# A vision tower's second stage: the second attention norm's factor from the first norm's variance, one wide product, and a new order of the loops

## The diff under test

Norm "4" no longer takes statistics. `x3` has mean 0 and variance v/(v + eps), with v the variance of norm "3"; GpSimd works the second factor out of v and the first factor, in two products, an addition and a power, before it writes `x3`. VectorE applies it in one product over 98x512 (the two copies of 4x64), without a subtraction. The orders of the four loops are changed, in part by rotation (a step at the end of a turn moves to the start of the next with its lag raised by one), in part truly: on GpSimd `base_attn` and `base_mlp` now stand ahead of the factors, the factor of norm "m" behind those of "5" and "6"; on TensorE `l3_w`, `l3_wi`, `l2_out` and `l3_in` shift by a place or more.

```diff
-LN = {"a": 3, "m": 4, "3": 3, "4": 3, "5": 3, "6": 3}
-POW = {n: 3 if n in POOL_NORMS else 2 for n in LN}
+LN = {"a": 3, "m": 4, "3": 3, "4": 1, "5": 3, "6": 3}
+POW = {"a": 2, "m": 3, "3": 3, "4": 4, "5": 2, "6": 2}
...
+            def rstd_twice(j):
+
+                rstd_pow(j, "3")
+                tt = nc.gpsimd.tensor_tensor
+                pool.wait_ge(S["pow_3"], POW["3"] * j + 2)
+                at_least(pool, S["ln_4"], LN["4"] * j)
+                at_least(pool, S["pow_4"], POW["4"] * j)
+                tt(ve["4"][:, :], mv["3"][:, :, 1], rstd["3"][:, :], ALU.mult).then_inc(S["pow_4"], 1)
+                pool.wait_ge(S["pow_4"], POW["4"] * j + 1)
+                tt(ve["4"][:, :], ve["4"][:, :], rstd["3"][:, :], ALU.mult).then_inc(S["pow_4"], 1)
+                pool.wait_ge(S["pow_4"], POW["4"] * j + 2)
+                tt(ve["4"][:, :], ve["4"][:, :], eps[:, :], ALU.add).then_inc(S["pow_4"], 1)
+                pool.wait_ge(S["pow_4"], POW["4"] * j + 3)
+                tt(rstd["4"][:, :], ve["4"][:, :], half[:, :], ALU.pow).then_inc(S["pow_4"], 1)
...
# GpSimd's loop
-                at(3, sum_experts, 1)
                 at(3, sum_experts, 2)
                 at(3, sum_experts, 3)
-                at(1, rstd_pow, "m")
-                at(6, base_ffn)
-                at(3, rstd_pow, "3")
+                at(4, base_attn)
+                at(5, base_mlp)
+                at(3, rstd_twice)
                 at(3, norm_apply, "3")
-                at(3, rstd_pow, "4")
                 at(4, rstd_pow, "5")
                 at(5, rstd_pow, "6")
-                at(4, base_mlp)
+                at(1, rstd_pow, "m")
                 at(1, norm_apply, "m")
+                at(2, sum_experts, 1)
                 at(6, route)
                 at(6, finish_pair)
-                at(3, base_attn)
+                at(5, base_ffn)
...
# VectorE
-                elif n == "4":
-                    ln_stats(n, j, lambda g: x3[:, g, :], "ln_3", LN["3"] * (j + 1))
...
                 if n == "4":
-                    ln_apply(n, j, lambda g: x3[:, g, :],
-                             lambda g: n3[:, g, 0:2 * C].rearrange("p (k c) -> p k c", k=2), "l1_g", j)
+
+                    dve.wait_ge(S["pow_4"], POW["4"] * (j + 1))
+                    dve.wait_ge(S["ln_3"], LN["3"] * (j + 1))
+                    at_least(dve, S["l1_g"], j)
+                    tt(n3[:, :, 0:2 * C].rearrange("p g (k c) -> p g k c", k=2),
+                       x3[:, :, :].unsqueeze(2).to_broadcast([CH, G, 2, C]),
+                       rstd["4"][:, :].unsqueeze(2).unsqueeze(3).to_broadcast([CH, G, 2, C]),
+                       ALU.mult).then_inc(S["ln_4"], 1)
...
# VectorE's loop
                 at(4, norm_stats, "6")
-                at(3, store_m)
-                at(2, norm_stats, "4")
                 at(3, add_fx)
                 at(3, norm_stats, "5")
                 at(2, norm_apply, "4")
                 at(5, rank_tokens)
                 at(3, norm_apply, "5")
                 at(2, lo_l1)
-                at(1, weigh, 0)
-                at(1, weigh, 1)
-                at(4, norm_apply, "6")
```

More of the change, by code:

```diff
@@ L170, in vit_tower @@
         NORMS = "am3456"
-        st = {n: sb(f"st_{n}", [CH, G, 6]) for n in NORMS}
-        mv = {n: sb(f"mv_{n}", [CH, G, 2]) for n in NORMS}
+        st = {n: sb(f"st_{n}", [CH, G, 6]) for n in "am356"}
+        mv = {n: sb(f"mv_{n}", [CH, G, 2]) for n in "am356"}
         ve = {n: sb(f"ve_{n}", [CH, G]) for n in NORMS}
@@ L1040, in at @@
                         step(i - lag, *args)
-                at(6, l3_out)
-                at(1, turn_xm)
-                at(2, ff1, 7)
                 at(5, turn_l3)
@@ L1050, in body2 @@
                 at(1, gate_mm)
+                at(1, ff1, 0)
+                at(3, l1_g)
+                at(4, l2_in, 1)
+                at(2, moe_out)
                 at(5, l3_w)
[L1052 to L1057, removed]
                 at(1, ff1, 1)
                 at(3, l1_qm)
+                at(4, l2_out)
                 at(1, ff1, 2)
+                at(5, l3_wi)
                 at(1, turn_gate)
-                at(5, l3_in, 0)
                 at(3, l1_mt)
                 at(1, ff1, 3)
+                at(5, l3_in, 0)
                 at(1, spread_gate, 0)
@@ L1079, in body2 @@
                 at(2, l1_q)
+                at(5, l3_out)
+                at(0, turn_xm)
+                at(1, ff1, 7)
             pe.wait_ge(S["wo_added"], NP)
@@ L1261, in at @@
                         step(i - lag, *args)
-                at(3, hi_l2)
-                at(1, store_gate, 3)
                 at(1, relu, 12)
                 at(1, relu, 13)
+                at(3, hi_l2)
                 at(2, k_exp)
+                at(2, q_exp)
                 at(1, relu, 14)
-                at(2, q_exp)
                 at(1, relu, 15)
@@ L1273, in body2 @@
                 at(3, l2_gelu, 0)
-                at(4, router_bias)
-                at(3, l2_gelu, 1)
                 at(0, relu, 0)
                 at(0, relu, 1)
+                at(3, l2_gelu, 1)
                 at(0, gate_exp)
+                at(4, router_bias)
                 at(0, relu, 2)
@@ L1286, in body2 @@
                 at(0, store_gate, 0)
+                at(0, store_gate, 1)
                 at(4, l3_gelu, 0)
-                at(0, store_gate, 1)
                 at(0, relu, 8)
@@ L1296, in body2 @@
                 at(1, k_bias_add)
+                at(0, store_gate, 3)
             run_lagged(act, NP, DEPTH, body2)
@@ L1736, in at @@
                         step(i - lag, *args)
+                at(2, weigh, 0)
+                at(2, weigh, 1)
+                at(5, norm_apply, "6")
                 at(3, k_max)
                 at(3, q_shift)
-                at(6, select_tokens)
                 at(6, add_b2)
@@ L1743, in body2 @@
                 at(0, norm_stats, "m")
+                at(6, select_tokens)
                 at(3, q_norm)
@@ L1746, in body2 @@
                 at(1, lo_xm)
-                at(5, lo_l3)
+                at(3, k_norm)
                 at(2, weigh, 3)
                 at(3, store_k_t)
-                at(3, k_norm)
+                at(5, lo_l3)
                 at(1, gate_scores)
+                at(3, store_kx)
                 at(2, add_experts)
-                at(3, store_kx)
                 at(2, norm_stats, "3")
+                at(1, gate_weights)
+                at(3, store_qm)
+                at(4, add_h4)
                 at(5, store_w_i)
-                at(1, gate_weights)
-                at(4, add_h4)
-                at(3, store_qm)
+                at(3, store_m)
                 at(4, norm_stats, "6")
-                at(3, store_m)
-                at(2, norm_stats, "4")
                 at(3, add_fx)
```

## The computation

```python
def _layernorm(x, axis=-1, eps=1e-05):
    m = jnp.mean(x, axis=axis, keepdims=True)
    v = jnp.var(x, axis=axis, keepdims=True)
    return (x - m) / jnp.sqrt(v + eps)
...
h = _L0_tok_ref(x, L0_tok_W, L0_tok_b)
h = h + _L0_attn_ref(_layernorm(h, axis=-1), ...)
h = h + _L0_ffn_ref(_layernorm(h, axis=-1), ...)
h = h + _L1_attn_ref(_layernorm(h, axis=-1), ...)   # it normalises its input again (ln1)
h = h + _L1_ffn_ref(_layernorm(h, axis=-1), ...)
```

## Baseline

| | |
|---|---|
| median of 3 runs | 1850.86 us (1848.2 to 1854.36) |
| profiled execution | 1847.7 us, span 1846.0 us |
| granted TensorE clock, mean | 0.967 of full |
| TensorE busy | 1728.5 us (94%) |
| VectorE busy | 1440.3 us (78%) |
| ScalarE busy | 1306.4 us (71%) |
| GpSimd busy | 966.0 us (52%) |

### Its profile

One profiled execution on the slowest core, in us unless ns is written; L12 is line 12 of the kernel. 1 busy time (PEld: TensorE's weight loads), 2 busy tenths in 40 slices (PEclk: granted clock), 3 DMA queues, 4 the chain that ended last, 5 costly groups with the idle time before them and its releaser, 6 DMA issues.

```text
span 1846.0 us, 42505 instructions
## 1 busy us (share of the span) xinstructions
PE 1728.5 (94%) x13900; PEld 1265.8 (69%) x13900; DVE 1440.3 (78%) x4940; ACT 1306.4 (71%) x3834; POOL 966.0 (52%) x978
## 2 busy tenths in 40 slices
PE   3799999999999999999979999999999999999976
PEld 3466666666666677667645777777777777777755
DVE  6476776776776776776756899999999999999973
ACT  0477777776776766776746788888888888888862
POOL 3445544534544544544314566666666666666642
PEclk8799999999999999999989999999999999999975
DMA  8266456456556555556220000000000000000000
GB/s 115 43 111 127 97 107 128 98 107 126 100 108 123 102 109 121 104 107 120 67 62 1 1 6 6 4 6 6 6 6 4 6 6 6 6 4 6 6 5 7
DMA packets 138777, 105.16 MB, mean 57 GB/s; under 512 B 45184, under 2 KB 125888, under 8 KB 138560
## 3 DMA queue, kind: packets, MB, share of 16 engines
q1 hardware_dynamic: 131376, 101.32, 28.2%
q10 hardware_dynamic: 7184, 1.14, 0.6%
HBM read 70.31 MB, written 32.11 MB: 55 GB/s over the span
## 4 chain that ended last, share of the span: by engine, by line
PE 59%; DVE 23%; ACT 8%; issue 6%; ACTq 1%; DMA 1%; POOL 1%; DVEq 0%; POOLq 0%; SPq 0%
PE bank L596 42%; PE bank L758 11%; DVE st L1413 4%; PE bank L780 3%; DVE prob_t L1429 3%; DVE prob_t L1644 2%; DVE mv L1417 2%; PE bank L710 2%; ACT L1214 2%; ACT hid L1192 2%; DVE n L1429 2%; DVE ctx_sb L1306 2%; DVE prob L1554 1%; ACTq L1090 1%; DVE x_parts L1306 1%
## 5 line engine op out<-in xcount | busy, mean ns | idle before, releaser
L1108 ACT ACTIVATE prob<-bank,nmax 98x196 f32<-98x196 f32 x1024 | 421.4, 434 | 62.2 <-DVE nmax L1444 60.7
L499 POOL COPY hid<-x_sb 64x1568 f32<-64x1568 f32 x128 | 393.4, 3074 | 115.1 <-DVE y_a L1429 80.8
L1444 DVE TENSOR_REDUCE nmax<-bank 98x2 f32<-98x392 f32 x512 | 264.3, 557 | 99.7 <-PE bank L596 99.6
L1192 ACT ACTIVATE hid<-bank,b_c 128x392 f32<-128x392 f32 x512 | 274.3, 583 | 65.7 <-PE bank L596 63.1
L758 PEld LDWEIGHTS bank<-ident,prob 98*98 98x98 f32 x2048 | 178.9, 128 | 70.2 <-issue 35.8
L758 PE MATMUL bank<-ident,prob 98*98 98x98 f32 x2048 | 222.5, 252 | 0.9 <-DVE prob_t L1455 0.6
L1108 ACT ACTIVATION_READ_ACCUMULATOR prob<-bank,nmax 98x1 f32 x1024 | 222.6, 217 | 0.0
L596 PE MATMUL bank<-x_a,g_sb 64*98 64x196 f32 x2048 | 216.7, 340 | 6.1 <-ACT prob L1108 2.6
L596 PEld LDWEIGHTS bank<-x_a,g_sb 64*98 64x98 f32 x2048 | 159.6, 163 | 69.3 <-issue 54.7
L596 PE MATMUL bank<-x_parts,w_hi 128*128 128x392 f32 x512 | 194.1, 379 | 0.5 <-ACT hid L1192 0.3
L596 PE MATMUL bank<-prob_t,v_tok 98*64 98x392 f32 x1024 | 192.4, 496 | 0.7 <-DVE ctx_sb L1306 0.7
(11 more groups left out here) (242 smaller groups left out, 3787.3 us busy)
## 6 DMA issues: line engine op xcount, KB each, us to landing
x_sb<-in_x_dram SPq DMA_DIRECT2D x192, 196.0 KB, 5.8
ctx_scratch<-ctx_sb SPq DMA_DIRECT2D x128, 196.0 KB
ctx_r<-ctx_scratch SPq DMA_DIRECT2D x64, 392.0 KB, 4.4
v_scratch<-v_lin SPq DMA_DIRECT2D x32, 98.0 KB, 2.1
v_tok<-v_scratch SPq DMA_DIRECT2D x64, 49.0 KB
out_dram<-ctx_sb SPq DMA_DIRECT2D x64, 49.0 KB
hid<-in_L_ffn_W_dram SPq DMA_DIRECT2D x1, 512.0 KB
hid<-in_L_ffn_W_dram ACTq DMA_DIRECT2D x1, 512.0 KB
```

The lines of the kernel that those rows point to most:

```text
L499: nc.gpsimd.tensor_copy(dst, src[:, :, :, HALF_PX * half:HALF_PX * (half + 1)])\
L1108: last = nc.scalar.activation(prob[c][0:CH, n * TOK:(n + 1) * TOK], bank[b][0:CH, i * TOK:(i + 1) * TOK], ACT.Exp, bias=nmax[c][:, n:n + 1 ...
L1192: nc.scalar.activation(hid[:, ep % 2, q % 4, :], bank[q % 2][:, 0:PAIR], ACT.Relu, bias=b1_c[:, q:q + 1]).then_inc(S["relu_done"], 1)
L1444: V.tensor_reduce(nmax[c][:, n:n + 3:2], bank[slot_banks("q", j, s // 2)[k % 2]][0:CH, 0:PAIR].rearrange("p (n t) -> p n t", n=2), AX_X, A ...
```

## On the chip

The kernel needs nearly the same time, 0.45% more.

The kernel took 1858.97 us (median of 7 runs, 1858.53 to 1861.39) against 1850.86 us before: ratio 1.0045, 95% interval 1.0035 to 1.0054. The profiled execution's span grew from 1846.0 to 1856.9 us, and all of it comes from the second stage's turns.

The account below looks back on a forecast made before the run. VectorE and TensorE, both nearly full in the second stage, were taken as the bound. VectorE's saving alone gave 42 us, TensorE's idle time allowed 35; with waits, 0.8 us per pair, 26 us, was taken: 1825 us, range 1812 to 1846.

Parts of the forecast that it names:

- the price of the work removed: Second stage, VectorE: statistics and aggregations about 1.0 us less, four applies of 1.09 become a 0.7 product; net 1.3 per pair.
- the longer factor chain on GpSimd: GpSimd before x3: x3 comes at about 1420.1, VectorE reaches the wide product at about 1421.5, about 1.4 us to spare.
- The way in which it was to become slower: GpSimd starts the factor chain late, VectorE waits about 1 us per pair before the wide product: 1882 us; slower, chance 0.10.
- the order of the two loops is otherwise mostly a rotation: Second stage: reordering is mostly rotation; GpSimd's two base additions leave the place beside VectorE's last apply; no size given.
- VectorE's busy time: Second stage, steady turn: VectorE busy 24.22 of 25.72 us, nearly full, so whatever it drops shortens the turn.
- 1.10 us of idle time: Second stage, TensorE: its idle time per turn limits the gain to 1.1 x 32 = 35 us.

## Afterwards

### Why the prediction was wrong

**The main cause.** In the changed kernel GpSimd's norm "m" and, right behind it in the new order, the first expert sum run beside VectorE's apply of norm "6". VectorE's first instruction there, 0.33 us by itself, takes up to 2.1 us: it stands still until GpSimd's instructions have ended, though no semaphore holds it. VectorE then comes late to the addition that empties the PSUM bank which TensorE's next transposes need, and TensorE waits 1.1 us per turn for it. With GpSimd's order alone put back, the changed kernel took 1836.28 us; with most of GpSimd's work at that place left out, and all orders as changed, 1811.38 us; as changed, it took 1858.97.

**Right: the price of the work removed.** The prediction gave 1.3 us of VectorE's time per pair for the four statistics, the four aggregations and the one product in place of four instructions. Its own terms (1.0 for statistics and aggregations, 1.09 for the four instructions, less 0.7 for the product) add up to 1.4; the product measured 0.66 us. The new computation in the old order took 1827.77 us, 20 less than the kernel before, where the prediction took off 26 to come to 1825. That it came so near is partly luck: there norm "5"'s apply also stopped meeting GpSimd's base additions (1.11 us instead of 2.19), which is in no term of the sum.

**Right: the longer factor chain on GpSimd does no harm.** `x3` was written at 1351.09 (1350.48 + 0.61) and the product began at 1352.42: 1.3 us to spare, where 1.4 were predicted. The way in which it was to become slower, VectorE waiting in front of the product, did not happen.

**Wrong: "the order of the two loops is otherwise mostly a rotation".** This step took the order as free; the prediction saw the two base additions move on GpSimd, but gave no price to where they went or to what then stood beside VectorE. The order costs 33 us: the old computation in the new order took 1880.96 us against 1847.87, ratio 1.0175. In VectorE's and TensorE's own lists little moves; what counts is which of GpSimd's instructions run beside which of VectorE's, and GpSimd's list was truly changed. Taking the two base additions away from VectorE's apply of norm "5" did help there (1.11 us for four instructions, 2.19 before). But they went beside the expert choice, where one instruction grew from 0.46 to 1.00 us. And VectorE, no longer held at norm "5", came to norm "6" while GpSimd was still at norm "m", with the first expert sum right behind. Before, norm "m"'s products were ending as that apply began, and the sum came behind `route`, which waits for VectorE to have passed this place. The kernel before, norm "6" and then norm "5", each with GpSimd's work beside it, and TensorE's wait for norm "5":

```profile
1403.05 1.10 DVE L1429 TENSOR_SCALAR prob_t<-ctx_sb,mv,rstd 98x128 f32<-98x128 f32 x4
...
1424.88 2.19 DVE L1429 TENSOR_SCALAR prob_t<-ctx_sb,mv,rstd 98x128 f32<-98x128 f32 x4
```

```profile
1401.91 1.19 POOL L479 TENSOR_TENSOR prob_t<-centred,rstd_m 98x256 f32<-98x256 f32 x2
...
1425.44 0.73 POOL L529 TENSOR_TENSOR base<-h,ctx_sb 98x256 f32<-98x256 f32 x1
1426.26 0.72 POOL L531 TENSOR_TENSOR base<-base,mb_b 98x256 f32<-98x256 f32 x1
```

```profile
1427.21 0.53 PE L710 MATMUL bank<-ident,prob_t 98*128 98x98 f32 x4 [0.90 <-DVE prob_t L1429]
```

With norm "m" alone beside it (the new computation in the old order) norm "6"'s apply took 1.76 us; with norm "m" and the expert sum, 2.87.

**Wrong: VectorE's busy time was read as work.** The 24.22 us of 25.72 held time in which instructions stood still, 1.9 us of it in three places: norm "5"'s apply took 2.19 us instead of 1.1, one `ql` 0.72 instead of 0.29, the last `comb` 0.61 instead of 0.19. The groups by form show it without any experiment: mean time of one over 1120 to 1720 us, before and after.

```profile
L1429 DVE TENSOR_SCALAR prob_t<-ctx_sb,mv,rstd 98x128 f32<-98x128 f32 x188 | 76.9, 470 | 0.0
L1306 DVE TENSOR_TENSOR ql<-ql,qmax 98x128 f32<-98x128 f32 x48 | 24.3, 505 | 1.7
L1306 DVE TENSOR_TENSOR above<-gs 98x256 f32<-98x256 f32 x23 | 10.5, 458 | 0.0
L1306 DVE TENSOR_TENSOR above<-above,tie_exp 98x256 f32<-98x256 f32 x23 | 9.8, 425 | 0.8
L1306 DVE TENSOR_TENSOR gexp<-gs,gmax 98x32 f32<-98x32 f32 x23 | 5.6, 244 | 0.8
```

```profile
L1443 DVE TENSOR_SCALAR prob_t<-ctx_sb,mv,rstd 98x128 f32<-98x128 f32 x180 | 90.1, 561 | 0.0
L1320 DVE TENSOR_TENSOR above<-gs 98x256 f32<-98x256 f32 x23 | 22.3, 971 | 0.0
L1320 DVE TENSOR_TENSOR above<-above,tie_exp 98x256 f32<-98x256 f32 x23 | 19.5, 848 | 0.8
L1320 DVE TENSOR_TENSOR gexp<-gs,gmax 98x32 f32<-98x32 f32 x23 | 15.7, 682 | 0.8
...
L1320 DVE TENSOR_TENSOR ql<-ql,qmax 98x128 f32<-98x128 f32 x46 | 13.7, 298 | 1.6
```

Per turn there are eight of the first and two of `ql`. The stalls grew by 8 x 0.091 + 0.513 + 0.423 + 0.438 us and fell by 2 x 0.207 on `ql`: 1.7 us more. The last instruction of `comb` lost its stall too (608 ns before, 192 after, 0.4 us less). What is left, 1.3 us, is about what the new computation saved, and so VectorE is busy as long as before.

**The turn grew although VectorE did not do more.** TensorE's waits for VectorE in 600 us went from 20.7 + 4.9 to 25.0 + 8.6 us. Divided by the turns in them (23.3 before and 22.8 after, 600 us over 25.72 and 26.30), that is 1.1 and 1.5 us per turn: most of the half microsecond by which a turn became longer. Before, too, TensorE waited for an instruction that stood still: the 20.7 us, 0.9 a turn, are its wait for norm "5"'s apply beside the base additions. So most of the 1.10 us of idle time that the prediction took as TensorE's limit was such a stall; the new order took it away and brought two for which TensorE waits longer.

**Open.** TensorE's, ScalarE's and VectorE's new orders were not tried one by one; together, with GpSimd in its old order, they cost 8.5 us (1836.28 against 1827.77). Norm "m" and the first expert sum were not made thin one at a time.

### What to carry to other kernels

Before an order of instructions is taken as neutral, lay VectorE's and GpSimd's timelines over each other and compare each VectorE instruction with the shortest of its own form: one that takes several times as long has stood still, and that time counts as busy. A form that meets GpSimd in every turn has no short one to compare with (the last `comb` took 602 to 611 ns in every turn before, 191 to 194 in the changed kernel), so look also at instructions of the same size. A new order has to be judged by what then runs side by side, above all beside instructions that another engine needs soon. When a change brings both less work and a new order, measure the two apart: here 20 us of gain were hidden under 33 us of loss.

### What the runs showed of the hardware

VectorE instructions that read and write SBUF can stand still while GpSimd works on SBUF, and their records show it as busy time: 331 ns at the shortest and 2107 ns at the longest for one form. When GpSimd's operations beside it were made thin and nothing was moved, the longest became 347 ns. It goes the other way too: GpSimd's small addition at 1352.59, begun inside VectorE's wide product, took 0.56 us, the same addition at 1346.53 0.20. The Trainium skill, in "SBUF — State Buffer", section "Who interferes with whom", states that VectorE's second pair of SBUF ports is GpSimd's too, that an instruction holds it from beginning to end, and that `tensor_scalar` in a two-port mode and instructions with two SBUF inputs use it. The trace agrees as far as it goes (no row shows a mode): the stalled ones are `tensor_scalar` and instructions with two SBUF inputs, while the product that takes one input from PSUM (`prob<-bank,b_c,prob`) has 625 ns beside GpSimd and without it.

Two things were not expected. The first is that one VectorE instruction can stay behind several of GpSimd's. The Trainium skill, in "SBUF — State Buffer", section "Summary: rules for kernel authors", speaks of the second one being blocked until the first finishes; in the turn shown of the changed kernel VectorE's instruction began beside the first of GpSimd's two products for norm "m" and came through only behind the expert sum, the third in a row, so the measurement goes further. With the new computation in the old order none of these instructions took over 0.69 us from 1120 to 1720 us, and the first two of norm "6" were both long, one beside each of GpSimd's products, so there VectorE did get in between. In a few turns of the changed kernel it did too (at 1410.35 the first two took 1253 and 1033 ns); what decides it, no run here shows. The second is that GpSimd's power over 98x4, about 1.0 us long, does not hold VectorE up: norm "5"'s four applies, from 1354.37 to 1355.48, took 1.11 us, their time without a stall, beside this one (GpSimd's timeline in the changed kernel):

```profile
1354.58 1.01 POOL L457 TENSOR_TENSOR rstd<-ve,half 98x4 f32<-98x4 f32 x1
```
